# Six one-hot picked fields, layer 3 on VectorE, and a new order of the queues in a tiled CIN tower

## The chip, the cores and the metric

The kernel runs on one core of one Trainium2 chip. The metric is the device time of one execution in microseconds (us); before the change the median of three runs is 267.23 us (265.77 to 267.77). Engines are named as in the profile: PE is TensorE's matmuls and PEld its weight loads, DVE is VectorE, ACT is ScalarE, POOL is GpSimd, SP is SyncE. An engine name with a q (SPq, ACTq) is a DMA issue on that engine's queue.

## The reference

For each of 1024 rows, 26 embedding rows of 32 floats are looked up, one from each table. They pass a two-layer compressed interaction network (CIN), whose two outputs are summed over the 32 floats, and then a small tower:

```python
e = stack([tbl_f[ids[:, f]] for f in range(26)], axis=1)      # 1024 x 26 x 32
x1 = einsum('bik,bjk,hij->bhk', e, e, W1) + b1                # 128 maps
x2 = einsum('bik,bjk,hij->bhk', x1, e, W2) + b2               # 128 maps
z = sum(concat([x1, x2], axis=1), axis=-1)                    # 1024 x 256
h = maximum(concat([z, dense_ctx], 1) @ W_top1 + b_top1, 0)   # 512
h = maximum(h @ W_top2 + b_top2, 0)                           # 256
y = h @ W_top3                                                # 1024 x 1
```

All arithmetic is float32. Seven tables have 1000 rows each; the others have 1250 to 125000.

## The kernel before, in words

**Algebra.** Since the outputs are summed over the 32 floats, the kernel multiplies pairs of fields first and sums over the floats on PE. The 26 fields are two sets of 13, A and W. For each tile of 128 rows (8 tiles, t = 0 to 7) and each set, DVE forms all products of two fields of the set (`pairs`), and PE multiplies them by a block-diagonal copy of all 26 fields and a slot of ones (`bd`), which gives every sum over the 32 floats of three fields, and of two. ACT copies these from four PSUM banks (`ring`) to `prod`; SP's DMAs move parts of `prod` to spare rows, so that the next products use all 128 rows; `interactions` and `first_order` then multiply by `vt`, the combined weights of the two layers, into `z_ps`. Three layers of the tower follow.

**Combined weights.** Before tile 0, PE multiplies W2 with a folded W1 (`v`, 26 fills of a bank, line 1027), ACT copies each to SBUF, DVE adds up the entries that belong to the same products (`fold_a`, `fold_v`, line 602) and packs them (lines 642 and 646), and PE transposes them into `vt` (line 982) after tile 0's products.

**Embedding rows.** 21 fields of each tile are fetched by POOL with one indirect DMA each (line 445), back to back, as far ahead as the two buffers `emb` and `ids_now` let it. Five fields with 1000 rows (`PICKED`) are not fetched: their tables lie in SBUF as three bf16 parts, DVE compares the ids, which a DMA has spread over all partitions (`spread_ids`), with the row numbers (`choose`, line 501, eight instructions), PE multiplies the resulting one-hot matrices with the tables (`pick`, line 904), and DVE adds the three parts (`add_parts`, line 509).

**DVE for a tile** (`form_pairs`). For A, and then for W: a transpose into `xe` (line 554), one into `own` in PSUM (556), two short ones that repeat fields on both sides of `xe` (568), and four products (576). W's `bd` blocks are divided: ACT writes two of the four groups, DVE the other two, from `own`, between the transposes of W (line 563). For tile 0 ACT writes all four.

**PE for a tile t**, in this order: 32 matmuls of A's pairs; layer 1 of tile t-1; 32 of W's pairs; the 40 picks of tile t+1; layer 2 of t-1 (line 932); `interactions` of A (879); layer 3 of t-1 (939); `interactions` of W (879 and 885); `first_order` (893, 895). The next tile's A products wait for `pairs` of A, for `bd` from ACT and for `bd` from DVE.

**ACT for a tile:** eight copies of A's banks to `prod`, the ReLU of layer 1, eight copies of W's banks, four small DMA issues (line 747), the ReLU of layer 2 (761), A's four `bd` groups, layer 3's result (`empty_y`), W's two `bd` groups, and `z`.

**SP for a tile:** once A's banks are empty, three moves of A (409 to 411), the first seven first-order moves (399), then, once W's are empty, one move of W (416), three into `extra_sb` (419), six more first-order moves (399), and the ids of the next tile (369). `interactions` of W waits for one semaphore that counts 411, 416 and the three of 419.

The time order inside each engine is that of the code; nothing schedules it again.

## Time and profile before

| | us |
|---|---|
| median of three runs | 267.23 (265.77 to 267.77) |
| the profiled execution | 265.31 |
| its span, first to last instruction | 263.3 |
| PE busy | 234.1 (89%), 2277 matmul records |
| PEld busy | 220.1 (84%) |
| DVE busy | 172.3 (65%) |
| ACT busy | 157.5 (60%) |
| POOL busy | 169.6 (64%), 168 gathers |
| DMA, mean over the span | 62 GB/s |

A share of busy time is an average over three stages that have different limits: the preparation up to PE's first tile, the seven tiles that look alike, and the last tile with the end of the tower. Idle time of an engine matters only where another engine waits for it. The profiled execution took 2.0 us more than its span.

### The profile page before, as it was taken

The page shows a single profiled execution, that of the slowest core. Times are in us where ns is not written, and L with a number is a line of the kernel's source. Part 1 is how long each engine was busy: PE and PEld are TensorE (multiplying, and loading weights), DVE is VectorE, ACT ScalarE, POOL GpSimd, SP SyncE. Part 2 cuts the span into 40 slices and gives each one's busy share as a digit, 9 for nine tenths or more (in the row PEclk, how much of TensorE's full clock was granted, in tenths as well). Part 3 has the DMA queues.
Part 4 walks back from the last instruction along what each step waited for, and adds up shares of the span by engine and source line. Part 5 has one row for each costly group of instructions (what it writes and reads, how often), then busy time and mean ns, then how long its engine had stood idle before and what let it go on. Part 6 is the DMA issues. An engine that isn't in the chain of part 4 may idle for free. (4 is left out here: it accounts for less than half of the span.)

```text
span 263.3 us, 6079 instructions
## 1 busy us (share of the span) xinstructions
PE 234.1 (89%) x2277; PEld 220.1 (84%) x2277; DVE 172.3 (65%) x392; ACT 157.5 (60%) x293; POOL 169.6 (64%) x175
## 2 busy tenths in 40 slices
PE   0799608977999999998999999989999999999986
PEld 0456308976999899998999899979998999899985
DVE  7976989999890789078906991599259915950000
ACT  5366873739657465747674766476647664766313
POOL 2787777787777777777777777777777777100000
PEclk9999965999999999999999999999999999999999
DMA  7942100213312330233123312321332123002200
GB/s 255 358 170 59 15 12 14 48 36 61 67 24 59 71 67 15 68 68 71 12 68 66 68 14 67 66 67 15 68 65 63 18 67 62 18 2 54 55 8 1
DMA packets 16337, 16.21 MB, mean 62 GB/s; under 512 B 5577, under 2 KB 13801, under 8 KB 16194
## 3 DMA queue, kind: packets, MB, share of 16 engines
q1 hardware_dynamic: 9746, 11.82, 16.1%
q0 software_dynamic: 5376, 2.76, 8.0%
q10 hardware_dynamic: 1200, 1.43, 1.6%
q8 instruction: 9, 0.15, 0.2%
q14 instruction: 6, 0.05, 0.1%
HBM read 10.03 MB, written 0.00 MB: 38 GB/s over the span
## 5 line engine op out<-in xcount | busy, mean ns | idle before, releaser
L445 POOL DMA_INDIRECT emb<-in_tbl,ids_now x168 | 168.8, 1005 | 54.9 <-issue 50.9
L865 PE MATMUL ring<-bd,pairs 128*91 128x108 f32 (+1 forms) x1024 | 100.1, 260 | 13.3 <-issue 10.0
L865 PEld LDWEIGHTS ring<-bd,pairs 128*91 128x91 f32 (+1 forms) x1024 | 98.0, 168 | 14.9 <-issue 14.8
L722 ACT ACTIVATE prod<-ring 91x432 f32<-91x432 f32 (+1 forms) x128 | 67.4, 529 | 30.3 <-PE ring L865 29.8
L576 DVE TENSOR_TENSOR pairs<-own,xe 128x896 f32<-128x896 f32 (+1 forms) x64 | 54.1, 913 | 0.3
L722 ACT ACTIVATE bd<-xe 32x416 f32<-32x416 f32 x50 | 48.3, 966 | 9.5 <-DVE xe L554 7.9
L879 PE MATMUL z_ps<-prod,vt 128*128 128x128 f32 x416 | 49.7, 277 | 1.9 <-DMA extra_sb<-prod 1.1
L879 PEld LDWEIGHTS z_ps<-prod,vt 128*128 128x128 f32 x416 | 47.6, 192 | 3.8 <-issue 2.2
L509 DVE TENSOR_REDUCE emb<-h_ps 128x160 f32<-128x480 f32 x8 | 5.2, 656 | 51.1 <-PE h_ps L904 43.2
L501 DVE TENSOR_SCALAR chosen<-ids_across,row_of 125x640 bf16<-125x640 int32 x64 | 31.7, 566 | 0.0
L1027 PE MATMUL ring<-w1s,w2t 128*128 128x365 f32 x52 | 19.8, 539 | 8.9 <-DVE w1s L530 8.4
L1027 PEld LDWEIGHTS ring<-w1s,w2t 128*128 128x128 f32 x52 | 11.0, 220 | 15.9 <-issue 12.1
L761 ACT ACTIVATE h_sb<-h_ps,columns_sb 128x128 f32<-128x128 f32 x14 | 4.4, 364 | 23.5 <-PE h_ps L932 17.1
L722 ACT ACTIVATE v<-ring 128x365 f32<-128x365 f32 x26 | 12.4, 476 | 10.1 <-PE ring L1027 7.8
L602 DVE TENSOR_TENSOR v<-v 128x52 f32<-128x52 f32 (+19 forms) x100 | 16.6, 244 | 1.8 <-ACT v L722 1.7
L554 DVE STREAM_TRANSPOSE xe<-emb 128x416 f32<-128x416 f32 x16 | 14.7, 920 | 3.4 <-DMA emb<-in_tbl,ids_now 2.3
L911 PE MATMUL h_ps<-z_sb,wt_sb 128*128 128x128 f32 x112 | 16.1, 285 | 0.0
L754 ACT ACTIVATE h_sb<-h_ps,columns_sb 128x128 f32<-128x128 f32 x28 | 8.0, 368 | 11.7 <-PE h_ps L915 11.7
L904 PE MATMUL h_ps<-small,chosen 125*128 125x96 bf16 x320 | 14.9, 206 | 0.0
L911 PEld LDWEIGHTS h_ps<-z_sb,wt_sb 128*128 128x128 f32 x112 | 14.7, 192 | 0.0
L904 PEld LDWEIGHTS h_ps<-small,chosen 125*128 125x128 bf16 x320 | 14.5, 98 | 0.3 <-issue 0.2
L932 PE MATMUL h_ps<-h_sb,wt_sb 128*128 128x128 f32 x112 | 14.1, 279 | 0.0
(68 smaller groups left out, 158.3 us busy)
## 6 DMA issues: line engine op xcount, KB each, us to landing
emb<-in_tbl,ids_now POOLq DMA_INDIRECT x168
ids_across<-in_picked_ids SPq DMA_DIRECT2D x8, 320.0 KB, 3.7
extra_sb<-prod SPq DMA_DIRECT2D x24, 78.0 KB
prod<-prod SPq DMA_DIRECT2D x8, 175.5 KB
w2t<-in_L_rec_W SPq DMA_DIRECT2D x1, 1216.0 KB, 10.5
cross_sb<-prod SPq DMA_DIRECT2D x72, 6.5 KB
prod<-prod SPq DMA_DIRECT2D x8, 143.0 KB
wt_sb<-in_W_top SPq DMA_DIRECT2D x2, 512.0 KB, 12.6
```

The costliest lines, as they stand in the source:

```text
L445: pool.indirect_dma_start(out=emb[par][:, K * f:K * f + K], out_offset=None, in_=tables[f][:, :], in_offset=bass.IndirectOffsetOnAxis(ap=i ...
L501: last = nc.vector.tensor_scalar(chosen[0:CHUNK_ROWS, c, :, :].rearrange("p f s -> p (f s)"), ids_across[0:CHUNK_ROWS].rearrange("p f s -> ...
L554: nc.vector.transpose(view(xe, XE0[x], [(1, SETS[x]), (XE, NS)]), blocks).then_inc(xe_ready[x], 1)
L576: return nc.vector.tensor_tensor(view(pairs, ROW0[x] + r, [(NP, NS)] + rows), view(own, own0, [(SETS[x], NS)] + own_steps), view(xe, XE0[x ...
L602: return nc.vector.tensor_tensor(dst, dst, view(v, of, of_dims), ALU.add)
L722: return nc.scalar.activation(dst, src, ACT.Copy)
L865: mm = pe.matmul(tile_bank(t, m)[0:ROWS[x], u * NJ * NG:(u + 1) * NJ * NG], pairs[:, s, ROW0[x]:ROW0[x] + ROWS[x]], bd[par][:, s].rearrang ...
L879: pe.matmul(z_ps[:, 0:P], vt[:, (VT_A, VT_W)[x] + f, :], prod[:, x, FIRST_SLOT[1 - x] + f, :], start=(x, f) == (0, 0), stop=False)
L904: mm = pe.matmul(h1_ps[:, f * PARTS * K:(f + 1) * PARTS * K], chosen[0:CHUNK_ROWS, c, f, :], small[0:CHUNK_ROWS, c, f, :, :].rearrange("p ...
L911: return pe.matmul(dst, wt1_sb[:, k, P * c:P * c + P], z_sb[:, k, :], start=start, stop=stop)
L932: mm = pe.matmul(h2_ps[:, P * c:P * c + P], wt2_sb[:, k, P * c:P * c + P], h1_sb[:, k, :], start=k == 0, stop=k == C1 - 1)
L1027: pe.matmul(ring_of(n)[:, 0:NV], w2t[:, EARLY[n - V_FILL0], :], w1s[:, 0:NV], start=True, stop=True).then_inc(fills, 1)
```

## The change

- **Six fields are picked**, not five. Field 11 moves from the fetched ones; POOL fetches 20 fields per tile, `choose` compares 6 x 128 ids per instruction, and `pick` has 48 matmuls. The sixth field's parts do not fit beside layer 1's bank, so they go to columns 256 and up of `z_ps`, with a second reduction in `add_parts`; PE then waits for `picked` before `interactions`.
- **W's blocks between A's pairs.** In tiles 2 to 7 DVE makes W's transpose into `xe` and its two `bd` groups before A's last product, and copies them from `xe` (SBUF) where it took `own` (PSUM) before. W's transposes into `own` follow after A's last product. In tile 0 DVE also writes two of W's four groups.
- **Layers 2 and 3.** Layer 2 has batch rows on the partitions: 4 matmuls of 256 columns with `h1_sb` as weights, where there were 8 of 128. Layer 3 leaves PE and ACT: DVE adds the bias, and multiplies and sums in one instruction (`finish`). The result goes out per tile.
- **SP.** The ids of tile t+2 are spread in the middle of tile t's moves, after the first seven first-order moves, in place of tile t+1's at the end of the tile. The three moves into `extra_sb` have a semaphore of their own, `extra_in`, which PE waits for after the 13 `interactions` of W.
- **Start.** ACT clears both `bd` tensors (with the ones in place), rounds the tables to bf16 between its copies of `v`, and does the packing. `pick` of tile 0 stands before fill 13 where it stood before fill 17. DVE folds A's part after A's pairs of tile 0, and W's part before W's transposes.
- ACT packs in tile 0 and empties `vt` before its four DMA issues.

```diff
-PICKED = 5
+PICKED = 6
+BESIDE_H1 = 5
-PICK0_BEFORE = 17
+PICK0_BEFORE = 13
+ROUNDED_BEFORE = (1, 9)
...
+        def picked_parts(f0, f1):
+            n = (f1 - f0) * PARTS * K
+            if f0 < BESIDE_H1:
+                return h1_ps[:, f0 * PARTS * K:f0 * PARTS * K + n]
+            c = 2 * P + (f0 - BESIDE_H1) * PARTS * K
+            return z_ps[:, c:c + n]
...
-                if not last:
-                    sp.wait_ge(chosen_ready, t + 1)
-                    spread_ids(t + 1)
...
                 move_first_order(t, 0, 7)
+                if spread:
+                    sp.wait_ge(chosen_ready, t + 2)
+                    spread_ids(t + 2)
...
                     sp.dma_start(extra_sb[OWN * i:OWN * i + OWN, :, :],
-                                 prod[IN_W:CROSSED, 1, f:f + 3 * EXTRA - 2:3, :]).then_inc(packed_of_w, 16)
+                                 prod[IN_W:CROSSED, 1, f:f + 3 * EXTRA - 2:3, :]).then_inc(extra_in, 16)
...
-                    for g in range(BD_BY_SCALAR, NG):
-                        last = nc.vector.tensor_copy(bd_part(par, 1, g), own_fields(1)[K * g:K * g + K])
-                    last.then_inc(bd_by_vector, 1)
...
+            def fill_block_diagonal(t, par):
+                dve.wait_ge(xe_ready[1], t + 1)
+                dve.wait_ge(bd_cleared, 1 if isinstance(t, int) and t == 0 else 2)
+                for g in range(BD_BY_SCALAR, NG):
+                    last = nc.vector.tensor_copy(bd_part(par, 1, g), xe_part(1, g))
+                last.then_inc(bd_by_vector, 1)
...
                 products_of(x, HALF2 + d2 * N2, [(1, d2)], N1, [(1, d2)], N1 + d2, [(1, d2)])
+                if x == 0 and not first:
+                    gathers_landed(1, t, par)
+                    transpose_set(1, t, par)
+                    fill_block_diagonal(t, par)
                 products_of(x, CROSSED, [(N2, N1), (1, N2)], 0, [(1, N1), (0, N2)], N1, [(0, N1), (1, N2)]
                             ).then_inc(pairs_ready[x], 1)
+
+            def finish(t):
+                dve.wait_ge(h2_done, t + 1)
+                dve.wait_ge(bt2_wt3_in, 16)
+                nc.vector.tensor_tensor(h2_sum, h2_ps[:, 0:H2], bt2_wt3[:, 0:H2], ALU.add).then_inc(h2_added, 1)
+                dve.wait_ge(h2_added, t + 1)
+                nc.vector.scalar_tensor_tensor(h2_sum, h2_sum, 0.0, bt2_wt3[:, H2:2 * H2], ALU.max, ALU.mult,
+                                               accum_out=y_sb[:, bass.ds(t, 1)]).then_inc(y_ready, 1)
...
-            fold_a()
+            split_dense_weights()
             add_parts(0, 0)
             form_pairs(0, 0, 0)
-            split_dense_weights()
+            fold_a()
+            split_dense()
+            fold_w()
             form_pairs(1, 0, 0)
...
                     form_pairs(1, t + u, u)
+                    finish(t + (u - 2))
...
                 empty_products(t, FILLS, NFILL)
+                if first:
+                    n = ADDED_FILL0 + len(VT_OF_W)
+                    pack_w()
+                    empty_vt(ADDED_FILL0, n)
+                    pack_a()
+                    empty_vt(n, TILE1)
                 move_last_field(t)
-                if first:
-                    empty_vt(ADDED_FILL0, TILE1)
-
-                else:
-                    empty_h2(t - 1)
...
-                for c in range(C2):
-                    for k in range(C1):
-                        mm = pe.matmul(h2_ps[:, P * c:P * c + P], wt2_sb[:, k, P * c:P * c + P],
-                                       h1_sb[:, k, :], start=k == 0, stop=k == C1 - 1)
+                if not (isinstance(t, int) and t == 0):
+                    pe.wait_ge(y_ready, t)
+                for k in range(C1):
+                    mm = layer2_of(k)
...
                     layer2(t - 1)
+                if not last:
+                    pe.wait_ge(picked, t + 2)
                 interactions(t, 0)
-                if not first:
-                    layer3(t - 1)
                 interactions(t, 1)
```

The order on DVE in a tile of the loop, from the transpose of A's fields into `xe` to the first product of W, before:

```order
L554 STREAM_TRANSPOSE xe<-emb 128x13x32
L556 STREAM_TRANSPOSE own<-emb 128x13x32
L568 STREAM_TRANSPOSE xe<-emb 128x3x32 x2
L590 COPY pairs<-own 128x32x13
L576 TENSOR_TENSOR pairs<-own,xe 128x32x28
L576 TENSOR_TENSOR pairs<-own,xe 128x32x18
L576 TENSOR_TENSOR pairs<-own,xe 128x32x3
L576 TENSOR_TENSOR pairs<-own,xe 128x32x42
L554 STREAM_TRANSPOSE xe<-emb 128x13x32
L556 STREAM_TRANSPOSE own<-emb 128x13x32
L563 COPY bd<-own 32x32x13 x2
```

And the same place now, on from A's third product:

```order
L581 TENSOR_TENSOR pairs<-own,xe 128x32x3
L556 STREAM_TRANSPOSE xe<-emb 128x13x32
L576 COPY bd<-xe 32x32x13 x2
L581 TENSOR_TENSOR pairs<-own,xe 128x32x42
L560 STREAM_TRANSPOSE own<-emb 128x13x32
L564 STREAM_TRANSPOSE xe<-emb 128x3x32 x2
```

W's transpose into `xe` and the two `bd` copies have moved ahead of A's last product (42 pairs), W's transpose into `own` behind it.

The order on SP in one tile, of the moves from A's first to the next tile's, before:

```order
L409 DMA prod<-prod 22x1664
L410 DMA prod<-prod 1x16x104
L411 DMA prod<-prod 27x1664
L399 DMA prod<-prod 13x128
L399 DMA prod<-prod 10x128
L399 DMA prod<-prod 3x128
L399 DMA prod<-prod 13x128 x2
L399 DMA cross_sb<-prod 13x128 x3
L416 DMA prod<-prod 10x1664
L419 DMA extra_sb<-prod 39x4x128 x3
L399 DMA cross_sb<-prod 13x128 x6
L369 DMA ids_across<-in_picked_ids 128x640
```

And now, from the first-order moves on:

```order
L405 DMA cross_sb<-prod 13x128 x3
L375 DMA ids_across<-in_picked_ids 128x768
L427 DMA prod<-prod 10x1664
L430 DMA extra_sb<-prod 39x4x128 x3
L405 DMA cross_sb<-prod 13x128 x6
L410 DMA out_y<-v 128x1
```

The ids (now 768 columns) stand ahead of the move of W, of the three into `extra_sb` and of the last six first-order moves; a small store of one tile's result closes the tile.

On ACT in tile 0, between the last copy of a W bank and tile 1, before and now:

```order
L747 DMA extra_sb<-prod 11x128 x3
L747 DMA extra_sb<-prod 6x128
L722 ACTIVATE vt<-ring 128x512 x3
L722 ACTIVATE vt<-ring 128x128
L722 ACTIVATE vt<-ring 128x384
L722 ACTIVATE vt<-ring 123x128
L722 ACTIVATE vt<-ring 128x512 x3
L722 ACTIVATE vt<-ring 128x128
L722 ACTIVATE bd<-xe 32x32x13 x6
```

```order
L741 ACTIVATE v<-v 128x13x22
L741 ACTIVATE v<-v 128x13
L741 ACTIVATE vt<-ring 128x384
L741 ACTIVATE vt<-ring 123x128
L741 ACTIVATE vt<-ring 128x512 x3
L741 ACTIVATE vt<-ring 128x128
L799 DMA extra_sb<-prod 11x128 x3
L799 DMA extra_sb<-prod 6x128
L741 ACTIVATE bd<-xe 32x32x13 x6
```

The four DMA issues have moved from ahead of the copies of `vt` to behind them, right before the six `bd` copies of tile 1.

## Rows read from the trace of the kernel before

**Rows 1.** Tile 6: us, busy us of PE, PEld, DVE, ACT, POOL (instructions), clock, DMA.

```profile
204.15:230.54 26.39, 25.95 (x274) 25.39 (x275) 17.54 (x30) 16.66 (x32) 16.20 (x17) 1.00 0.21 40
```

**Rows 2.** PE in order of time (start, us, operation, idle before it): tiles 0, 1, 6, 7.

```profile
40.37 14.36 PE L865 MATMUL ring<-bd,pairs 128*105 128x108 f32 x128 [9.96 <-issue]
...
70.70 6.09 PE L865 MATMUL ring<-bd,pairs 128*105 128x108 f32 x64
...
218.29 1.87 PE L904 MATMUL h_ps<-small,chosen 125*128 125x96 bf16 x40
220.00 2.02 PE L932 MATMUL h_ps<-h_sb,wt_sb 128*128 128x128 f32 x16
221.85 3.07 PE L879 MATMUL z_ps<-prod,vt 128*128 128x128 f32 x26
224.84 0.60 PE L939 MATMUL h_ps<-h_sb,columns_sb 128*1 128x128 f32 x4
225.37 3.17 PE L879 MATMUL z_ps<-prod,vt 128*128 128x128 f32 x26
...
230.54 6.14 PE L865 MATMUL ring<-bd,pairs 128*105 128x108 f32 x64 [0.44 <-DVE bd L563]
```

**Rows 3.** DVE in order of time, between the picks of tile 7 and its products.

```profile
220.20 0.66 DVE L509 TENSOR_REDUCE emb<-h_ps 128x160 f32<-128x480 f32 x1 [8.36 <-PE h_ps L904]
...
227.00 0.92 DVE L554 STREAM_TRANSPOSE xe<-emb 128x416 f32<-128x416 f32 x1
227.76 0.65 DVE L556 STREAM_TRANSPOSE own<-emb 128x416 f32<-128x416 f32 x1
228.45 1.84 DVE L563 COPY bd<-own 32x416 f32<-32x416 f32 x2
```

**Rows 4.** Groups by form on DVE: line, out<-in, forms, count, busy us, mean ns.

```profile
L642 DVE COPY v<-v 128x351 f32<-128x351 f32 x1 | 0.3, 336 | 0.0
L642 DVE COPY v<-v 128x13 f32<-128x13 f32 x1 | 0.2, 171 | 0.0
L563 DVE COPY bd<-own 32x416 f32<-32x416 f32 x14 | 12.8, 917 | 0.3
```

**Rows 5.** SP's queue (ids, W's move in tile 6), the ids' landing, tile 7's chain.

```profile
201.16 0.52 SPq L369 DMA_DIRECT2D ids_across<-in_picked_ids  x1
...
219.36 0.72 SPq L416 DMA_DIRECT2D prod<-prod  x1
...
DMA to landing us min/median/max: 3.4/3.7/7.3
...
255.00 0.71 PE z_ps L893 x4
```

**Rows 6.** POOL: all gathers (ns min/median/max), then the three beside tile 2's `choose`.

```profile
L445 POOL DMA_INDIRECT emb<-in_tbl,ids_now x168: 940/944/2940, 5.6 to 224.3; - x168
...
L445 POOL DMA_INDIRECT emb<-in_tbl,ids_now x3 | 3.3, 1107 | 0.9 <-issue 0.9
```

**Rows 7.** Preparation and tile 0: DVE, PE and ACT in order of time, then two groups.

```profile
20.12 2.85 DVE L602 TENSOR_TENSOR v<-v 128x24 f32<-128x24 f32 x24 [1.73 <-ACT v L722]
24.85 0.66 DVE L509 TENSOR_REDUCE emb<-h_ps 128x160 f32<-128x480 f32 x1 [1.89 <-PE h_ps L904]
...
35.50 0.90 DVE L554 STREAM_TRANSPOSE xe<-emb 128x416 f32<-128x416 f32 x1 [0.95 <-DMA emb<-in_tbl,ids_now]
...
44.70 8.33 DVE L602 TENSOR_TENSOR v<-v 128x24 f32<-128x24 f32 x50
...
60.77 1.61 PE L982 MATMUL ring<-ident,v 128*128 128x128 f32 x13 [0.21 <-ACT vt L722]
...
55.31 3.69 ACTq L747 DMA_DIRECT2D extra_sb<-prod  x4
...
L722 ACT ACTIVATE bd<-xe 32x416 f32<-32x416 f32 x50 | 48.3, 966 | 9.5 <-DVE xe L554 7.9 <-issue 1.2
L501 DVE TENSOR_SCALAR chosen<-ids_across,row_of 125x640 bf16<-125x640 int32 x64 | 31.7, 566 | 0.0
```

More of the change, by code:

```diff
@@ L206, in emptied_s_at, with dlrm_kernel @@
     return fills_before(t) + m + 1
-def dlrm_kernel(nc, dense, ids, picked_ids, tables, small_tables, wt1, wt1_dense, wt2, columns, w1, w2, out):
+def dlrm_kernel(nc, dense, ids, picked_ids, tables, small_tables, wt1, wt1_dense, wt2, columns, bt2_and_wt3, w1, w2, out):
     DD, BATCH = dense.shape
@@ L581, in form_pairs @@
             def form_pairs(x, t, par, last=False):
-                transpose_set(x, t, par)
+                first = isinstance(t, int) and t < 2
+                if x == 0:
+                    gathers_landed(0, t, par)
+                    dve.wait_ge(picked, t + 1)
+                    dve.wait_ge(bd_ready, t)
+                    dve.wait_ge(pairs_ready[1], t)
+                    transpose_set(0, t, par)
+                else:
+                    dve.wait_ge(pairs_ready[0], t + 1)
+                if first and x == 1:
+                    gathers_landed(1, t, par)
+                    transpose_set(1, t, par)
+                transpose_own(x, t, par)
+                if first and x == 1:
+                    fill_block_diagonal(t, par)
                 if x == 1 and not last:
@@ L717, in _ @@
                 form_pairs(1, t, t % 2, last=True)
+                finish(t - 2)
+            for t in range(NT - 2, NT):
+                finish(t)
         @block.scalar
@@ L774, in last_mlp @@
                                          bias=bt1_sb[:, c:c + 1]).then_inc(last_h1_out, 1)
-                act.wait_ge(h2_done, NT)
-                for c in range(C2):
-                    nc.scalar.activation(h2_sb[:, c, :], last_h2_ps[c][:, 0:P], ACT.Relu,
-                                         bias=bt2_sb[:, c:c + 1]).then_inc(last_h2_out, 1)
-                empty_y(NT - 1)
             def empty_z(t):
@@ L1079 @@
     out = nc.dram_tensor("out_y", (batch, 1), F32, kind="ExternalOutput").ap()
-    dlrm_kernel(nc, dense, ids, picked_ids, tables, small_tables, wt1, wt1_dense, wt2, columns, w1, w2, out)
+    dlrm_kernel(nc, dense, ids, picked_ids, tables, small_tables, wt1, wt1_dense, wt2, columns, bt2_and_wt3, w1, w2, out)
     r = run_bass_kernel_spmd(nc, [arrays], core_ids=[0])
```

241 lines of the change are left out of this document (117 added, 124 removed).

## Prediction

> **What bounds the kernel now.** I read the busy time by stretch first, then PE's timeline for idle time, then the timelines of DVE, SP and POOL in one tile. PE has 25.95 us of its own in tile 6's 26.39 [rows 1]; the gap of 0.44 stands ahead of the next tile's products, released by DVE's `bd` copies [rows 2]. Between the products of tile 1 (70.70) and of tile 7 (230.54) lie six tiles in 159.84 us, 26.64 each [rows 2]. So PE and a DVE chain are almost level: from the first reduction after the picks (220.20) to the next products (230.54) the chain takes 10.34 us [rows 2, 3], and PE has 9.9 us of other work meanwhile. POOL is level too: 21 gathers of 0.944 us with 0.30 between them are 26.2 us, and the three beside `choose` take 1.107 [rows 6], which makes 26.7. That is why the mean lies above tile 6's 26.39. Three things must therefore get shorter together.
>
> **A tile of the loop.** I work out when the next products could start, as each of four limits has it.
>
> *PE's own work.* Added: 8 picks at (220.00 - 218.29)/40 = 0.043 us, 0.34. Removed: layer 3, 0.53 (224.84 to 225.37). Layer 2 took 1.85 (220.00 to 221.85) [rows 2]; its columns are as many as before, in half the instructions, so I take 0.1 off (bounds: nothing, and 0.2). 25.95 + 0.34 - 0.53 - 0.1 = **25.66**.
>
> *DVE's chain.* From 26.39 [rows 1]: the picks end 0.34 later. The second reduction has a fifth of the first one's 0.66 [rows 3]; I take 0.2 (0.13 to 0.3). W's transposes into `xe` and `own` took 1.45 ahead of the `bd` copies (227.00 to 228.45); only the first is left, in full 0.92 [rows 3], so -0.53. A's last product and the `bd` copies only change places. The two `bd` copies cost 1.84 [rows 3], and they now read SBUF in place of PSUM. No row has that form. A copy with both ends in SBUF takes 336 ns for 351 elements and 171 for 13 [rows 4]: 0.49 ns per element and 0.165 fixed. The copy from PSUM takes 917 ns for 416 [rows 4], 1.8 ns per element beside the same fixed part. The ends are thus 0.37 us and 0.92 us each; ACT's copy of this very pattern from `xe` takes 0.966 [rows 7], so the pattern itself, one element in four written, is dear. I take half the part that grows, 0.54 each, -0.75 for two. Sum: 26.39 + 0.34 + 0.2 - 0.53 - 0.75 = **25.65**; with copies as slow as now, 26.4; with the fastest, 25.3.
>
> The Trainium skill (VectorE: DVE Perf Modes, section on what auto-detection checks) gives the reason for such a halving: an fp32 copy with source and destination in SBUF and an even outermost dimension runs on two ports, from PSUM it cannot. By that rule the chain is the 25.65, without it the 26.4. The rows for `v` agree with the two-port rate; no row shows it for a destination of every fourth element.
>
> *SP.* In tile 7, where SP's queue was the end of everything, first order starts 24.46 us after the products (255.00 - 230.54) [rows 2, 5]; the six matmuls take about 0.7. The ids' issue, 0.52 and a gap of 0.04, now stands in the middle of this chain [rows 5], while before it was behind it, in slack. 24.46 + 0.56 + 0.7 = **25.7**. The small store of a result stands between tiles, where SP has 9 us to spare.
>
> *POOL.* 20 gathers are 24.9 us; four of them beside a longer `choose` and one beside the `bd` copies add 0.16 each: **25.8**, and POOL starts with a lead of two gathers, so it need not be the end. The Trainium skill (SBUF — State Buffer, section on the two separate sides) says that a two-port DVE instruction locks GpSimd out for its whole length, and the other way round. Read strictly, each `bd` copy could wait for a gather of 0.94, and the halved copies would be worth nothing. The measured lengthening beside `choose`, 0.16 per gather [rows 6], speaks against such long waits.
>
> The limits lie within 0.2 of each other. Since any one may be late (the issues of SP vary, DMA landings too), I take 25.85 per tile: six tiles save 6 x (26.64 - 25.85) = **4.7 us**. Covered work: `finish` (two instructions of 256 elements, under 1 us) and the wider `choose` (31.7/64 = 0.495 each now [rows 7], x 1.2 at most, +0.8 for eight) fall in DVE's idle 8.4 us before the reduction [rows 3]. Without that cover they would cost 1.7 per tile. ACT loses two ReLUs and `empty_y`, and waits for others anyway. The new wait for `picked` on PE ends 1.1 us after the picks, beneath layer 2's 1.7. The wait for layer 2's result in `finish` stands ahead of `choose` on DVE; layer 2 is by then most of a tile old.
>
> **Up to tile 1.** The DVE no longer clears `bd` or splits the tables alone, so I let PE's fills start 0.6 earlier, and give 0.5 of it back for ACT's roundings of the tables between its copies of `v` (bounds 0 and 2: the ring of four banks covers most of a rounding). The picks of tile 0 stand four fills and three transposes earlier, an estimate of 3.5. The first reduction comes at 24.85 - 0.6 - 3.5 + 0.34 + 0.5 = 21.6 [rows 7]. A's pairs take 6.8 (28.4), then now `fold_a` 2.85, the split of the dense features 1.2, `fold_w` 2.85 again [rows 7]: 35.3. Before, W's transposes began at 35.50, when the gathers landed [rows 7]; those land 1.25 earlier (34.2) and no longer decide. Then three transposes, 1.9, and DVE's `bd` copies, 1.1: 38.4, against 40.37 [rows 2], since ACT's four blocks (4 x 0.966 [rows 7]) are divided. PE has then idled some 8 us in place of 10, and as before starts cold.
>
> From there: W's pairs 3.4, `choose` 4.6, two folds of 26 instructions at (8.33 - 2.85) each [rows 7]: 38.4 + 0.1 + 3.4 + 4.6 + 11.0 = 57.5. ACT packs, 0.6, PE turns A's part, 1.6 [rows 7], ACT copies the last, 0.4: 60.1. Now ACT issues its four DMAs, 3.1 to 3.7 [rows 7], and only then writes the six `bd` blocks of tile 1, 6 x 0.966 = 5.8 [rows 7]. That gives 69.3 for tile 1's products against 70.70: **-1.4**, though PE would be ready at 67.6. The gain of tile 0 is partly lost here, to ACT's queue.
>
> **The end.** Tile 7 has no ids in SP's chain, so it stays at 24.46. After it, layer 2 on half the instructions, two DVE instructions for two ReLUs, layer 3 and a copy: about **-0.3** (bounds: -0.8 and +0.3, for a store from 128 partitions of 4 bytes each).
>
> **Sum.** 4.7 + 1.4 + 0.3 = 6.4. Against the profiled execution (265.31, its span 263.3 and 2.0 around it) that is 258.9. That execution lay 1.9 under the median of the runs shown, 267.23, so for a median I say 267.23 - 6.4 = **260.8**.
>
> **Rivals.**
> - *The `bd` copies are no faster* (the pattern limits them, or GpSimd's gathers do). The chain gives 26.4, PE and SP are slack; six tiles save 1.4, tile 1 starts at 70.2 (0.5 saved), the end 0.3: 2.2, or **265.0**. For it: ACT takes 0.966 for the same pattern. Against it: the rows of `v`. 0.22.
> - *PE alone limits*, with SP's landings on time and POOL ahead: 25.6 per tile, 6.2 saved, and tile 1 at 68.8: 8.4 in all, **258.8**. 0.12.
> - *The ids block W's moves* (the other side). 384 KB of ids are queued right ahead of the move of W. That move is issued at 219.36 - 204.15 = 15.2 now, 15.8 then, and PE wants it at 225.37 - 204.15 = 21.2, then 20.9 [rows 2, 5]. The ids take 3.7 us to land in the median, 7.3 at worst [rows 5]. If the move lands behind them, at 15.2 + 3.7 + 1 = 19.9, there is 1 us to spare; at 7.3 it is 2.6 late, on five tiles. It decides the sign from 1.3 us of delay per tile on; at 2.6 it costs 13 and the time is **268 to 270**. Against it: the median; 7.3 is the longest of eight landings. 0.10.
> - *The gain is not there*, as ACT's longer queue in tile 0 and a late first reduction make tile 1 start at 71 to 72 and the tiles keep 26.4: **267**. 0.06.
>
> The forecast has 0.50. The likely cases reach from 258.8 to 265.0; the slower ones are the 2 in 10 left out, with the lowest values: range **258.5 to 265.8**. A measurement of this kernel can tell about 1%, 2.7 us, from no change. Faster by more: the forecast, the PE case and a third of the first rival, 0.70. Within: the rest of that rival and most of the last, 0.19. Slower: 0.11.
>
> **What would show it.** Right: products 25.7 to 26.0 apart from tile 2 on; DVE's `bd<-xe` form near 0.54 us; PE's gap ahead of first order, from `cross_sb`, under 0.3; gathers back to back and at least a microsecond ahead; tile 0's products at 38 to 39, tile 1's at 69 to 70, released by ACT's `bd`. Wrong: `bd<-xe` at 0.9; a wait of `interactions` of W for `prod<-prod`; DVE waiting for gathers; tile 0 at 40 or later because DVE's folds moved ahead of W's transposes.

## The result, and the profile after

The changed kernel takes **276.22 us** in the median of four runs (275.64 to 282.94), the kernel before 266.50 (265.51 to 267.77, four runs). The ratio is **1.0355, 95% interval 1.0288 to 1.0421**: slower, where 260.8 was forecast (range 258.5 to 265.8), with a chance of 0.70 for faster. The ratio and its interval leave out executions in a slower state of the chip, such as the one of 282.94. The profiled execution took 276.3, its span 274.3; the forecast for such an execution was 258.9.

The timeline of PE in the changed kernel (start, us, operation, idle before it): products of A in tiles 0, 1, 4, 6 and 7, three first orders, layer 1 of the last tile. It answers to [rows 2].

```profile
40.09 14.40 PE L913 MATMUL ring<-bd,pairs 128*105 128x108 f32 x128 [8.61 <-DVE bd L576]
71.48 6.16 PE L913 MATMUL ring<-bd,pairs 128*105 128x108 f32 x64 [1.40 <-issue]
...
150.63 6.09 PE L913 MATMUL ring<-bd,pairs 128*105 128x108 f32 x64
...
176.41 0.71 PE L942 MATMUL z_ps<-prod,vt 128*128 128x128 f32 x4 [1.01 <-DMA cross_sb<-prod]
...
203.46 6.08 PE L913 MATMUL ring<-bd,pairs 128*105 128x108 f32 x64
...
231.59 0.71 PE L942 MATMUL z_ps<-prod,vt 128*128 128x128 f32 x4 [2.24 <-DMA cross_sb<-prod]
...
232.36 7.74 PE L913 MATMUL ring<-bd,pairs 128*105 128x108 f32 x64
...
258.51 0.71 PE L942 MATMUL z_ps<-prod,vt 128*128 128x128 f32 x4 [1.83 <-DMA cross_sb<-prod]
...
259.81 3.68 PE L960 MATMUL ring<-z_sb,wt_sb 128*128 128x128 f32 x16
```

Read by stages against the forecast: tile 1 starts at 71.48 instead of 69.3 (+2.2). Tiles 1 to 6 take 160.88 instead of 6 x 25.85 = 155.1 (+5.8); five of them 26.40 in the mean, the sixth 28.90. From tile 7's products to the end are 41.94 us instead of 32.46 (+9.5). The three make 17.5, and 276.3 - 258.9 is 17.4.

The last stage first. SP's queue and DVE's last instruction of the changed kernel, in order of time:

```profile
257.37 9.14 SPq L410 DMA_DIRECT2D out_y<-v  x3
...
266.07 0.08 DVE L630 DVE_READ_ACCUMULATOR v<-v 128x1 f32 x1
```

The kernel before, SP's queue at its end:

```profile
261.62 0.29 SPq L427 DMA_DIRECT2D out_y<-v  x1
```

The result of tile 7 is there at 266.15 and the last store is issued at once. The span ends at 274.3: **8.1 us for 512 bytes**, one row of 4 bytes from each of 128 partitions. Before, 4 KB from one partition were stored in 263.3 - 261.62 = 1.7 us. That is +6.4. The rest is PE at its lower clock, some 3.3: the products took 7.74 for some 6.1, layer 1 3.68 for 2.05, each behind a wait for a landing, 2.24 and 1.83.

The busy time by stretch in the changed kernel (us of PE, PEld, DVE, ACT, POOL, instructions; granted clock; DMA share; GB/s):

```profile
126.00:128.00 2.00, 2.00 (x24) 2.00 (x23) 2.00 (x4) 1.48 (x3) 1.70 (x2) 1.00 0.84 14
...
202.00:204.00 2.00, 1.31 (x12) 1.31 (x13) 1.76 (x5) 0.31 (x2) 1.39 (x3) 1.00 0.98 11
...
234.00:236.00 2.00, 2.00 (x13) 2.00 (x12) 0.91 (x4) 0.82 (x2) 0.00 (x0) 0.50 0.00 0
```

The first two stretches lie behind stores in the loop: the DMA share is 0.84 and 0.98 while only 14 and 11 GB/s are moved. Behind the other two stores of tiles 2 to 5 it rises to 0.77 and 0.76. The share adds up the time of packets (in e3, below, it reaches 2.61 in one stretch), so it says that packets stay long in the engines. They are not the store's own: at the very end of the execution, while the last store is waited for, it is 0.00 to 0.04. At 234 the granted clock is 0.50, the lower level (1.2 GHz), after PE had stood 2.24 us for a landing.

ACT in tile 6, in order of time:

```profile
208.10 0.53 ACT L741 ACTIVATE prod<-ring 105x432 f32<-105x432 f32 x1 [0.21 <-issue]
212.20 0.53 ACT L741 ACTIVATE prod<-ring 105x432 f32<-105x432 f32 x1 [3.57 <-remote]
213.24 0.53 ACT L741 ACTIVATE prod<-ring 105x432 f32<-105x432 f32 x1 [0.50 <-remote]
```

ACT stands 3.57 and 0.50 us in the middle of eight like copies, for something that the profile doesn't know. The chain of waits runs through it: the moves of A start late, SP's last six first-order moves are issued 22.19 us after the products (225.65 - 203.46), 19.16 in tile 5, and PE then waits 2.24 for them. Nothing of the kind is in the trace before.

### The profile page after: what moved, and what is told of

Same layout as the page of the kernel before. It is cut to its first block, busy times and chain, and to the rows that moved or that the text cites. A ratio compares the mean times of both kernels' runs of the same rounds, so it can differ in the third digit from the quotient of the medians.

```text
span 274.3 us, 6059 instructions
## 1 busy us (share of the span) xinstructions
PE 233.3 (85%) x2245; PEld 221.1 (81%) x2245; DVE 175.8 (64%) x409; ACT 158.0 (58%) x280; POOL 160.8 (59%) x167
## 3 DMA queue, kind: packets, MB, share of 16 engines
q0 software_dynamic: 5120, 2.63, 13.2%
## 4 chain that ended last, share of the span: by engine, by line
SPq 40%; PE 23%; DMA 5%; issue 4%; ACT 2%; another core or an unknown queue 2%; DVE 1%; DVEq 0%
SPq L405 25%; PE ring L913 15%; SPq L430 6%; DMA cross_sb<-prod 5%; PE z_ps L927 2%; PE z_ps L942 2%; SPq L416 2%; SPq L427 2%; SPq L418 2%; ACT prod L741 1%; SPq L417 1%; PE ring L960 1%; SPq L375 1%; DVE v L636 1%
## 5 line engine op out<-in xcount | busy, mean ns | idle before, releaser
L462 POOL DMA_INDIRECT emb<-in_tbl,ids_now x160 | 160.0, 1000 | 52.1 <-issue 48.1
L913 PE MATMUL ring<-bd,pairs 128*91 128x108 f32 (+1 forms) x1024 | 101.8, 262 | 10.5 <-DVE bd L576 8.6
L913 PEld LDWEIGHTS ring<-bd,pairs 128*91 128x91 f32 (+1 forms) x1024 | 100.0, 171 | 11.4 <-issue 11.4
L741 ACT ACTIVATE bd<-xe 32x416 f32<-32x416 f32 x48 | 46.6, 970 | 28.7 <-DVE xe L556 17.7
L503 DVE TENSOR_SCALAR chosen<-ids_across,row_of 125x768 bf16<-125x768 int32 x64 | 39.1, 680 | 2.6 <-DMA ids_across<-in_picked_ids 2.1
L1069 PEld LDWEIGHTS ring<-w1s,w2t 128*128 128x128 f32 x52 | 10.2, 207 | 17.4 <-issue 13.2
L628 DVE TENSOR_TENSOR v<-h_ps,v 128x256 f32<-128x256 f32 x8 | 3.3, 418 | 29.4 <-PE h_ps L987 29.4
L636 DVE TENSOR_TENSOR v<-v 128x52 f32<-128x52 f32 (+16 forms) x100 | 16.9, 245 | 0.2
L741 ACT ACTIVATE z_sb<-z_ps 128x128 f32<-128x128 f32 x8 | 2.2, 277 | 24.3 <-PE z_ps L944 24.2
L987 PE MATMUL h_ps<-wt_sb,h_sb 128*128 128x256 f32 x64 | 15.6, 386 | 0.0
L806 ACT ACTIVATE h_sb<-h_ps,columns_sb 128x128 f32<-128x128 f32 x28 | 8.0, 368 | 10.0 <-PE h_ps L964 10.0
```

Source lines behind the costliest of these rows:

```text
L462: pool.indirect_dma_start(out=emb[par][:, K * f:K * f + K], out_offset=None, in_=tables[f][:, :], in_offset=bass.IndirectOffsetOnAxis(ap=i ...
L503: last = nc.vector.tensor_scalar(chosen[0:CHUNK_ROWS, c, :, :].rearrange("p f s -> p (f s)"), ids_across[0:CHUNK_ROWS].rearrange("p f s -> ...
L636: return nc.vector.tensor_tensor(dst, dst, view(v, of, of_dims), ALU.add)
L741: return nc.scalar.activation(dst, src, ACT.Copy)
L913: mm = pe.matmul(tile_bank(t, m)[0:ROWS[x], u * NJ * NG:(u + 1) * NJ * NG], pairs[:, s, ROW0[x]:ROW0[x] + ROWS[x]], bd[par][:, s].rearrang ...
L1069: pe.matmul(ring_of(n)[:, 0:NV], w2t[:, EARLY[n - V_FILL0], :], w1s[:, 0:NV], start=True, stop=True).then_inc(fills, 1)
```

## The experiments

All ratios are against the kernel before, run beside it on the same chip, where it had medians of 265.7 to 266.3. One execution of each kernel was profiled.

### One store of 32-byte rows (e1_one_store)

The eight stores go, one at the end writes 128 rows of 32 bytes.

```diff
-                store_result(t - 2)
-                sp.dma_start(out[bass.ds(t * P, P), :], y_sb[:, bass.ds(t, 1)])
+                sp.wait_ge(y_ready, NT)
+                sp.dma_start(out.rearrange("(p t) o -> p (t o)", t=NT), y_sb)
```

> The changed kernel, but the eight stores of 128 rows x 4 bytes are one store at the end, of 128 rows x 32 bytes (all eight results of a row together). Theory A, the small stores: they cost the end (8.1 us from the last issue to the end of the span, where the kernel before had 1.7), ACT's stop of 3.6 us in tile 6 and, through it, the half clock in tile 7 (1.6). Then tile 6 takes 26.4 in place of 28.9, the end shrinks by 5 to 6, and the time is near 266.5, 9 to 10 below the changed kernel. Theory B, the stop and the half clock come from ACT's and DVE's changed code: tile 6 keeps 28.9, only the end shrinks, and the time is 270 to 271.

Measured: 265.61 us (10 runs), ratio **0.9944 [0.9903, 0.9984]**. SP's queue at the end:

```profile
261.77 0.36 SPq L410 DMA_DIRECT2D out_y<-v  x1
```

The span ends at 263.6: 1.8 us for eight times the bytes in as many rows. The kernel is level with the one before, as the first theory had it, and ACT's stop and the slow products of tile 7 have gone too (6.17).

### One store of 512-byte rows (e2_row_store)

PE turns the results, DVE copies them, and eight rows of 512 bytes are stored.

```diff
+                pe.transpose(z_ps[0:NT, 0:P], y_sb, ident[:]).then_inc(y_turned, 1)
+            nc.vector.tensor_copy(y_rows[:], z_ps[0:NT, 0:P]).then_inc(y_out, 1)
+                sp.dma_start(out.rearrange("(t p) o -> t (p o)", p=P), y_rows[:])
```

> As the run with one store, but PE turns the eight result columns into eight rows first, DVE copies them from PSUM, and one store writes eight rows of 512 bytes. Theory A: the turn and the copy add 0.8 us to the end, the store is as fast as before the change (1.7); 265.5 to 267. If 32-byte rows are nearly as slow as 4-byte ones, this run is 4 to 5 us under the one with 32-byte rows. Theory B: 269 to 270.

Measured: 267.84 us (10 runs), ratio 1.0046 [1.0008, 1.0084]. The end of PE, DVE and SP in order of time:

```profile
264.24 0.27 PE L1009 MATMUL z_ps<-ident,v 128*8 128x128 f32 x1 [0.99 <-DVE v L630]
264.56 0.28 DVE L738 COPY y_rows<-z_ps 8x128 f32<-8x128 f32 x1 [0.37 <-PE z_ps L1009]
264.86 0.33 SPq L412 DMA_DIRECT2D out_y<-y_rows  x1
```

The store takes 266.5 - 264.86 = 1.6 us. Rows of 32 bytes are thus as good as rows of 512 within 0.2 us, and the turn, 0.7 us, is not worth it. The rest of the 2.2 us between the medians of e1 and e2 is not the store: in the profiled executions e2 began tile 1 at 74.61 where e1 did at 73.32, and its layer 1 took 3.12 for 2.05.

### The stores alone, in the kernel before (e3_before_columns)

Seven stores of 128 adjoining 4-byte rows are added: six in the loop, one behind the result.

```diff
+                if t >= 2:
+                    sp.dma_start(column_out[bass.ds(t * P, P), :], zero[:]).then_inc(columns_done, 16)
             sp.dma_start(out.rearrange("b o -> o b"), y_sb).then_inc(out_done, 16)
+            sp.dma_start(column_out[bass.ds(0, P), :], zero[:]).then_inc(columns_done, 16)
```

> The kernel before, with seven added stores of 128 rows x 4 bytes (a column of zeros to a tensor of its own): one at the end of SP's moves of tiles 2 to 7, one behind the result. Theory A: the end grows by 6 us, and one or more tiles lose 1 to 4 us: 273 to 277. Theory B: the stores alone do not stop any engine, and an added store behind the result costs under 1: 267 to 268.

Measured: 272.99 us (4 runs), ratio 1.0261 [1.0199, 1.0322]. SP's queue at the end:

```profile
260.81 0.28 SPq L432 DMA_DIRECT2D out_y<-v  x1
261.14 0.35 SPq L433 DMA_DIRECT2D column_out<-zero  x1
```

The span ends at 268.6, 7.5 us behind the last issue. The loop's tiles kept their length here (PE's products at 70.97 and 229.67, six tiles in 158.7), so in the kernel before the six stores inside were covered. The first theory was right on the end, and wrong on the tiles. That the changed kernel was hurt by them because a DMA landing ends each of its tiles is argued, not shown.

### All eight at the end (e5_columns_at_end)

```diff
-                store_result(t - 2)
-            for t in range(NT - 2, NT):
+            for t in range(NT):
                 store_result(t)
```

> The changed kernel with all eight stores of 128 rows of 4 bytes issued one behind the other once the last tile's result is there, and none in the loop. Theory A (a store of 4-byte rows holds the DMA engines for microseconds; in the loop it disturbs what runs beside it, at the end it is waited for): tile 6 loses its 2.5 us and its stop of ScalarE, tile 7 its half clock (1.65), so products of tile 7 start at 229.8 to 231 instead of 232.4 and the last reduction ends at 261.5 to 262.5 instead of 266; behind it eight stores lie where one cost 8.1. If they go through the DMA engines one after the other at 7 us each, the span is above 310; if a store's time is that of a landing which several share, it is 262 + 9 to 12 = 271 to 274. Theory B (the stops of tile 6 and the half clock have nothing to do with the stores and come with the higher DMA load of the ids and moves): the last reduction still ends at 265 to 266.5, and the span is 274 or more.

Measured: 273.25 us (4 runs), ratio 1.0205 [1.0080, 1.0330]. SP and DVE at the end:

```profile
256.51 7.62 SPq L410 DMA_DIRECT2D out_y<-v  x8
...
263.68 0.08 DVE L629 DVE_READ_ACCUMULATOR v<-v 128x1 f32 x1
```

Seven stores stand in the queue from 256.5 on, the eighth is issued at 263.8 and the span ends at 272.1: 8.3 us, as for one. Tiles 1 to 6 take 156.65 (75.59 to 232.24) instead of 160.88, without ACT's stop. This divides the cost of the stores: 4.2 us in tiles 1 to 6 and the slow products of tile 7 in the loop, 6.4 at the end. Of the 4.2, 3.6 are tile 6 alone (28.90 and 25.27), the one with ACT's stop; the five tiles ahead of it lost 0.6 together. The median of e5 is only 3.0 below the changed kernel's, since its preparation was slower with the same code: the profiled execution began tile 1 at 75.59, 4.1 later.

### What makes the small rows slow (e8, e9, e11, e12)

e8 puts the added rows of e3 512 bytes from each other, e11 16 bytes; e12 makes the rows 16 bytes long and lets them adjoin. e9 is the changed kernel with all its stores in place and a result laid out so that a store's rows lie 32 bytes apart.

```diff
e8 +    sp.dma_start(column_out[:, t:t + 1], zero[:], ...)        # column_out 128 x 128
e11 +   sp.dma_start(column_out[t, :, 0:1], zero[:], ...)         # column_out 8 x 128 x 4
e12 +   sp.dma_start(column_out[t], zero[:])                      # zero 128 x 4
e9 +    sp.dma_start(out.rearrange("(p t) o -> p (t o)", t=NT)[:, t:t + 1], y_sb[:, bass.ds(t, 1)], ...)
```

> The kernel before with seven added stores of 128 rows of 4 bytes as in the run with added columns, but each row goes 512 bytes from the next instead of 4 bytes. The added stores write zeros that are no output. Theory A (what costs is the size of a row: 4 bytes are slow wherever they go): as with adjoining rows, the last store ends 7 to 8 us behind its issue, the whole 271 to 274. Theory B (what costs is that 4-byte rows adjoin and wait for each other's part of memory; rows of 32 bytes did not show it): the last store ends within 2 to 2.5 us, span 262.5 to 264.5, the whole 266 to 268.

> The changed kernel with its eight stores where they are, each of 128 rows of 4 bytes, but the result laid out so that a store's rows lie 32 bytes from each other (the eight tiles' values of a partition adjoin instead). Theory A (rows of 4 bytes that adjoin in one store are what costs; the added columns 512 bytes apart were as cheap as none): the last store ends 1.7 to 2.2 us behind its issue, tile 6 and tile 7 have no stop and no half clock from it, and the kernel takes what it takes with one store of 32-byte rows, 265 to 267. Theory B (32 bytes apart are still within one block that memory reads and writes as a whole, and only far-apart rows escape): the end still costs 3 us or more and the whole is 269 to 276. Theory C (stores of any kind inside this kernel's loop disturb its ids and moves): the end is short, but tiles 6 and 7 are long, 268 to 272.

> The kernel before with the seven added stores of 128 rows of 4 bytes, each row 16 bytes from the next. They write zeros that are no output. Theory A (rows written into the same block of 32 bytes wait for each other, and 4-byte rows that adjoin put eight into one such block): two rows share a block, and the last store costs between the 1.8 us of rows far apart and the 7.5 of adjoining ones, 2.4 to 4. Theory B (it is adjoining rows that cost, whatever the block): 1.8 us as with rows 512 bytes apart, the whole within 1 us of before. Theory C (the block is 64 bytes or more, and rows 32 bytes apart escaped for another reason): 5 us or more.

> The kernel before with seven added stores of 128 adjoining rows of 16 bytes. They write zeros that are no output. Theory A (rows that share a block of 32 bytes wait for each other): two rows share a block, as with rows of 4 bytes 16 bytes apart, so the last store costs the same as there, 2.4 to 4 us. Theory B (adjoining is what costs, in proportion to the number of rows): 7 to 8 us as with adjoining rows of 4 bytes. Theory C (only rows of 4 bytes are slow, and only if they adjoin): 1.8 us.

| rows of one store | from last issue to the end | time, ratio |
|---|---|---|
| 128 x 4 B, adjoining (e3) | 7.5 | 272.99, 1.0261 [1.0199, 1.0322] |
| 128 x 4 B, 16 B apart (e11) | 2.0 | 266.89, 1.0026 [0.9978, 1.0074] |
| 128 x 4 B, 32 B apart (e9, changed kernel) | 1.8 | 266.01, 1.0006 [0.9965, 1.0047] |
| 128 x 4 B, 512 B apart (e8) | 1.8 | 267.20, 1.0042 [0.9994, 1.0091] |
| 128 x 16 B, adjoining (e12) | 2.2 | 266.36, 1.0019 [0.9972, 1.0066] |

The last issues of e8, of e11 and of e12, each from SP's queue; the spans end at 263.9, 265.7 and 264.0:

```profile
262.06 0.35 SPq L433 DMA_DIRECT2D column_out<-zero  x1
```

```profile
263.67 0.35 SPq L433 DMA_DIRECT2D column_out<-zero  x1
```

```profile
261.79 0.35 SPq L433 DMA_DIRECT2D column_out<-zero  x1
```

And e9 by stretch, two of the windows shown of the changed kernel:

```profile
126.00:128.00 2.00, 2.00 (x24) 2.00 (x23) 2.00 (x4) 1.42 (x3) 1.69 (x2) 1.00 0.11 16
...
234.00:236.00 2.00, 2.00 (x21) 2.00 (x20) 0.00 (x0) 0.64 (x2) 0.00 (x0) 1.00 0.00 0
```

With its rows apart, the same store leaves the DMA share at 0.11 instead of 0.84. Whose packets those are shows in the share of the queue that POOL's gathers go through, over the whole execution, first the changed kernel, then e9:

```profile
q0 software_dynamic: 5120, 2.63, 13.2%
```

```profile
q0 software_dynamic: 5120, 2.63, 7.2%
```

The same 5120 packets stay twice as long. In the six other runs of the changed kernel that have no adjoining 4-byte rows in the loop, e1, e2 and e4 to e7, it is 6.5% to 6.7%. So while such a store is under way, the gathers' packets are held up. e9 starts tiles 0 and 1 at 40.08 and 71.49, like the changed kernel; then come 156.63 us for six tiles (160.88) and 33.98 for the last stage (41.94): 12.2 less in the profiled executions, 10.2 in the medians. **It takes both, rows of 4 bytes and rows that adjoin:** 128 rows of 4 bytes are cheap when they lie apart, and 128 adjoining rows of 16 bytes are cheap too. One number orders all the runs, the distance from the start of one row to the next: 4 bytes is dear, 16 and more are cheap, whatever the row holds. Distances between 4 and 16 were not tried. My theory of blocks of 32 bytes, in which rows wait for each other, foretold 2.4 to 4 us for two rows to a block; 2.0 and 2.2 lie just under that, which speaks against it but does not rule out a small effect of this kind. Why 128 rows 4 bytes apart are so dear stays open.

The Trainium skill (DMA: Bandwidth & Descriptors, Specifications) says that transfers below 512 B make the DMA engine read, modify and write. That rule puts rows of 4, 16 and 32 bytes in one class; the trace parts them by where they lie. The Trainium skill (Collectives: The Full Stack, Rules for kernel authors) gives 32-byte alignment of a buffer as what prevents a read-modify-write. e1, whose rows are so aligned, agrees with it. But e9's last store, whose rows start 28 bytes behind a multiple of 32, is as cheap (1.8 us), and so nearly are e11 and e12, where every second row starts 16 bytes off. So no run here shows that alignment decides.

### The ids behind the moves (e4_ids_last, e6_one_store_ids_last)

e4 is e2, and e6 is e1, with the ids of tile t+2 issued after the last first-order move of tile t.

```diff
                 move_first_order(t, 0, 7)
-                if spread:
-                    sp.wait_ge(chosen_ready, t + 2)
-                    spread_ids(t + 2)
...
                 move_first_order(t, 7, NW)
+                if spread:
+                    sp.wait_ge(chosen_ready, t + 2)
+                    spread_ids(t + 2)
```

> As the run with rows of 512 bytes, but the ids of tile t+2 are spread behind the last first-order move of tile t, not in the middle. In the changed kernel PE waited 0.7 to 1.0 us in each of tiles 1 to 5 for the last first-order move, and the ids' issue (0.56) stands ahead of it. If SP's queue sets the tile, each of five tiles gets 0.5 shorter: 2 to 3 us under the run with 512-byte rows, about 263.5. If the landing, not the issue, is what is late, the two are equal.

> One store of 128 rows of 32 bytes at the end, and the ids of the tile after next spread behind the last first-order move. Both parts were measured alone or with the turn on TensorE: the ids at the end of the tile took 5.3 us off (267.8 to 262.5), the store without the turn 2.2 us (267.8 to 265.6), of which 0.8 was seen in the turn itself. If they add up (theory A): 260.5 to 262, span 258.5 to 259.5, with tile periods of 25.4 to 25.8. If half of the 2.2 was noise of placement (theory B): 261.7 to 262.5. If ids at the end of the tile only helped because the turned kernel's tiles were out of step: 265 or more.

Measured: e4 262.54 us, 0.9870 [0.9788, 0.9952], against e2's 267.84; e6 263.65 us, 0.9878 [0.9761, 0.9994], against e1's 265.61. In the profiles six tiles fall from 156.95 to 153.97 and from 157.76 to 153.56. So the ids in mid-tile cost 0.5 to 0.7 us in each tile, as a mean over six. The rest of the 5.3 us between the medians of e2 and e4 lies outside these tiles: e2's profiled execution began tile 1 1.7 later (74.61 and 72.95), and its layer 1 was slow. SP's queue in tile 4 of the changed kernel:

```profile
165.77 0.52 SPq L375 DMA_DIRECT2D ids_across<-in_picked_ids  x1
...
169.78 4.78 SPq L405 DMA_DIRECT2D cross_sb<-prod  x6
```

The same in e4, and PE's first order there, which no longer waits:

```profile
169.15 4.78 SPq L407 DMA_DIRECT2D cross_sb<-prod  x6
173.97 0.52 SPq L377 DMA_DIRECT2D ids_across<-in_picked_ids  x1
...
175.20 0.62 PE L944 MATMUL z_ps<-prod,vt 128*128 128x128 f32 x4
```

The two tile 4s begin at 150.63 and 150.60. e6 missed its expected 260.5 to 262. Layer 1 of its last tile, behind a wait of 1.92 for the last move, in the timeline of PE:

```profile
251.83 0.71 PE L940 MATMUL z_ps<-prod,vt 128*128 128x128 f32 x4 [1.92 <-DMA cross_sb<-prod]
...
253.41 3.22 PE L958 MATMUL ring<-z_sb,wt_sb 128*128 128x128 f32 x16
```

The same 16 matmuls take 2.05 in e4, behind a wait of 1.76. So the lower clock at the very end comes without any 4-byte row, and adding up medians left it out. From tile 7's products to the end e6 took 34.49 us and e4 32.98, though e4 also turns its results; tile 1 and the six tiles differ by less than half a microsecond. So the 1.1 us between the medians of e4 and e6 go with the clock at the end, as far as one profile of each can tell.

### The table's rest before the comparisons (e7_rounding_first)

```diff
-            choose(0, 0, CHUNKS // 2)
             subtract_part(0)
+            choose(0, 0, CHUNKS // 2)
```

> As the kernel with one store and the ids last, but VectorE takes the table's first rest (subtract, 1.8 us) before it compares the first half of ids. Theory A: TensorE's stall of 2.9 to 3.4 us in the fold's products comes from ScalarE's wait for that rest, which stood behind VectorE's wait for the ids (2.0) and four comparisons (2.6). With the rest first it is there at 11.1 instead of 13.9, ScalarE rounds at once, TensorE's stall is under 1 us, and tile 0 starts 1.5 to 2.8 us earlier (40.0 to 38.8 from 41.6), the whole 259 to 260. Theory B: the table is taken up by the picks, which wait for the comparisons anyway, and these end at the same time or later: then the gain in the fold is lost at the picks and the whole is within 0.5 of the kernel without this edit.

Measured: **259.00 us** (258.52 to 259.66, 4 runs), ratio 0.9704 [0.9607, 0.9802]. The preparation of the changed kernel, then of e7, DVE, ACT and PE in order of time:

```profile
9.56 2.51 DVE L503 TENSOR_SCALAR chosen<-ids_across,row_of 125x768 bf16<-125x768 int32 x4 [2.08 <-DMA ids_across<-in_picked_ids]
...
13.82 1.53 ACT L741 ACTIVATE small<-prod 125x1536 bf16<-125x1536 f32 x1 [4.25 <-DVE prod L496]
...
15.86 5.14 PE L1069 MATMUL ring<-w1s,w2t 128*128 128x365 f32 x16 [3.43 <-ACT v L741]
...
23.08 0.66 DVE L513 TENSOR_REDUCE emb<-h_ps 128x160 f32<-128x480 f32 x1 [3.37 <-PE z_ps L953]
```

```profile
7.35 10.78 PE L1067 MATMUL ring<-w1s,w2t 128*128 128x365 f32 x26 [7.35 <-DVE w1s L533]
...
9.15 1.76 DVE L494 TENSOR_TENSOR prod<-prod,small 125x1536 f32<-125x1536 f32 x1 [1.83 <-ACT small L739]
...
10.95 1.53 ACT L739 ACTIVATE small<-prod 125x1536 bf16<-125x1536 f32 x1 [1.53 <-DVE prod L494]
...
21.43 0.66 DVE L511 TENSOR_REDUCE emb<-h_ps 128x160 f32<-128x480 f32 x1 [2.12 <-PE z_ps L951]
```

DVE waited for the ids with the subtraction behind it; ACT waited for the subtraction with the copies of `v` behind it; PE waited for a free bank. With two calls exchanged, PE does 26 fills without a gap, and tile 0 starts at 38.39 instead of 41.66 in e6, 3.3 us earlier. Another 2.0 come at the end, where e7's layer 1 took 2.05 and e6's 3.22 (32.47 and 34.49 from tile 7's products on), while e7's six tiles were 1.2 longer. Part of the gain at the start was the clock, too. e6 by stretch:

```profile
18.00:20.00 2.00, 2.00 (x4) 1.13 (x4) 1.60 (x3) 0.63 (x2) 1.69 (x2) 0.50 0.42 115
```

After its stall, 2.00 long, the fills ran at 1.2 GHz (granted 0.50) in e6; the changed kernel, whose stall was longer (3.43), had 1.00 in the same stretch and eight matmuls instead of four. That is why e6 began tile 0 1.6 us later than the changed kernel (41.66 and 40.09).

### First-order moves on two queues (e10_moves_on_two_queues)

In the last tile three of the last six moves are issued by ACT.

```diff
-                move_first_order(sp, 7, NW)
+                move_first_order(sp, 7, 10 if t == NT - 1 else NW)
                 move_last_field(t)
+                if last:
+                    move_first_order(act, 10, NW)
```

> The kernel with one store, ids last and the rest first, and in the last tile alone three of the last six first-order moves are issued by ScalarE, behind its four, instead of SyncE. Theory A (SyncE's queue sets the end: TensorE waits 1.76 us for the last of these moves): SyncE's last issue starts at its 243.1 + 2 x 0.78 = 244.7 instead of 247.1, ScalarE's at 242.6 + 2 x 0.8 = 244.2, TensorE's first order starts when its own work ends, at 247.3 instead of 249.0, and the whole is 1.6 to 1.8 us shorter, 257.2 to 257.6. Theory B (two queues that issue at once slow each other, or the landing takes longer than 1.9 with both): half of that or nothing, 258 to 259.

Measured: **257.37 us** (257.22 to 257.52, 4 runs), ratio **0.9683 [0.9659, 0.9707]**, faster than both kernels. First order of the last tile in e7, then the queues and first order in e10:

```profile
249.04 0.71 PE L940 MATMUL z_ps<-prod,vt 128*128 128x128 f32 x4 [1.76 <-DMA cross_sb<-prod]
```

```profile
242.22 2.41 ACTq L390 DMA_DIRECT2D cross_sb<-prod  x3
243.45 2.41 SPq L390 DMA_DIRECT2D cross_sb<-prod  x3
...
247.32 0.61 PE L942 MATMUL z_ps<-prod,vt 128*128 128x128 f32 x4
```

The wait of 1.76 is gone, and with it a place where the clock fell in e6. From tile 7's products to first order are 247.32 - 224.18 = 23.14 instead of 24.51; the medians differ by 1.6. The two were run on different chips, so that small difference rests on the profile.

## Why the prediction was wrong

**The step that failed is the end**: "about -0.3 (bounds: -0.8 and +0.3, for a store from 128 partitions of 4 bytes each)". The last stage took 41.94 us instead of 32.46. The store cost +6.4, and PE's lower clock another 3.3; of that, the 1.6 of the products went with the stores in the loop, while a slow layer 1 is seen without adjoining 4-byte rows too (3.12 in e2, 3.22 in e6, 3.01 in e9, for 2.05), so the stores don't explain it. The bound of +0.3 had no row behind it; the only store of the trace was one of 4 KB from one partition, as unlike the new one as can be, and I let it bound the cost from above. With wider rows and a fast layer 1 the step would have stood: e7's last stage is 257.0 - 224.53 = 32.47, the forecast 32.76 - 0.3 = 32.46. e9, with rows apart and a slow layer 1, took 33.98.

**"The small store of a result stands between tiles, where SP has 9 us to spare"** failed in the same way. SP's issue did fit, 0.52 us. What I did not ask is what the store would do to packets of other queues, which share the DMA engines. It held up the gathers' (13.2% for 7.2%), and tiles 1 to 6 took 4.2 us more than without such stores (e5) or with their rows apart (e9). No engine waited for a late gather, though, and how the stores cost the tiles is open for most of it: 3.6 of the 4.2 come with ACT's stop in tile 6, which is in the changed kernel's trace and in none of the others. So it went with the adjoining rows, but one trace shows it, and what ACT waited for no trace tells.

**A tile of the loop** was forecast at 25.85 and took 26.40 in tiles 1 to 5. PE's work, DVE's chain and POOL were sized well: `bd<-xe` took 1.13 for two, layer 2 1.8, gathers were not waited for. Rows of DVE, POOL and PE in the changed kernel:

```profile
94.55 1.13 DVE L576 COPY bd<-xe 32x416 f32<-32x416 f32 x2
...
94.36 0.95 POOL L462 DMA_INDIRECT emb<-in_tbl,ids_now  x1 [0.30 <-issue]
...
87.67 1.96 PE L987 MATMUL h_ps<-wt_sb,h_sb 128*128 128x256 f32 x8
```

That answers the first rival: the copies took 0.56 us each where 0.54 was forecast and 0.92 had been the time from PSUM. It also answers the fear that copies and gathers shut each other out: the two copies ran while a gather was under way, neither was longer for it, and the gathers' mean is 1.000 us, 1.005 before.

SP's term was short. It gave first order 24.46 + 0.56 = 25.02 us after the products; in tiles 1 to 5 it came after 25.51 to 25.78, the most in tile 4 (176.41 - 150.63). There the issues stood within 0.1 of where I had put them, and first order began 1.85 after the last of them, 1.14 in tile 7, from where I had the 24.46 [rows 5]; in tile 3 it was the issues that came late. It isn't the gathers alone, which don't run in tile 7: in e4's tile 4 they run, and first order begins 1.27 after the last issue without a wait. Why landings vary so stays open. But the trace before held a longer case than tile 7. In its tile 1, whose products began at 70.70, PE waited for the same landing until 25.87 us after them:

```profile
96.57 0.71 PE L893 MATMUL z_ps<-prod,vt 128*128 128x128 f32 x4 [0.28 <-DMA cross_sb<-prod]
```

The ids' 0.56 fits e4 and e6, and with the ids behind the moves six tiles take 154.74 in e7, 25.79 each. The rival in which SP decides was not among mine: I had the ids block W's move by their bytes, which no run showed, not their issue by its place.

**Up to tile 1**: "0.5 of it back for ACT's roundings (bounds 0 and 2)" was a stall of 3.43. The ring does cover a rounding; it does not cover a rounding that waits for DVE, which waits for the ids. The first reduction came at 23.08 instead of 21.6, tile 0 at 40.09 instead of 38.4. In e7, without that stall, they come at 21.43 and 38.39. The prediction's sign for "tile 0 at 40 or later" thus came true for another reason than the one that it named: the folds ahead of W's transposes took what they had been given. From tile 0 on the path was as described: 31.4 us to tile 1, forecast 30.9, and ACT's six `bd` blocks behind its four DMA issues release the products.

**The sum** of the mistakes: 10.2 us for the adjoining rows (276.22 to e9's 266.01), 2.0 for the ids (e1 to e6), 4.7 for the rest behind the comparisons and its clock (e6 to e7). These are differences of medians taken on different chips, so each is good to about a microsecond. What is left is e7's 259.0, and its profiled execution, 259.06, lies beside the 258.9 of the sum. That is partly luck: the sum held 0.56 per tile for ids in mid-tile, and e7 has them at the end. The terms for what the change computes held; those for where it stores and waits did not. None of the four rivals was the mechanism. The one for slower had its chance from a transfer with rows; the transfer without a row had none.

## What to carry to other kernels

Keep the 4-byte rows of one store to HBM from adjoining: gather results in SBUF and store 16 bytes or more per partition, or spread the rows; such a store ended in about 2 us where adjoining 4-byte rows took 8. A transfer is to be priced on the shared DMA engines and by its landing, not only by its place in a queue, and an unseen form has no upper bound in the row of a very different one. When an engine gets a wait for a load, what stands behind it should be what nobody else needs: exchanging two calls on VectorE started the first tile 3.3 us earlier, half of it through the clock.

## What the runs showed of the hardware that was not expected

- A store of 128 adjoining 4-byte rows takes 7.5 to 8.3 us to the end of the span, the same rows 16, 32 or 512 bytes apart 1.8 to 2.0, adjoining rows of 16 and 32 bytes 2.2 and 1.8. The distance from one row's start to the next orders them: 4 bytes is dear, 16 and more are cheap.
- Eight such stores in one queue, issued over 7.3 us, end as soon after the last issue as one (8.3 against 8.1), so they overlap.
- While such a store is under way, packets of other queues stay longer in the DMA engines: those of the gathers 13.2% of the engines' time in the changed kernel, 6.5% to 7.2% without adjoining 4-byte rows in the loop.
- A float32 copy of 416 elements to every fourth place took 0.56 us with both ends in SBUF and 0.92 from PSUM, beside a running gather that it neither delayed nor waited for.
- The last of the first-order moves landed from 1.2 to 1.85 us after its issue in like tiles of one execution; the cause is open.
- After a wait of 1.8 to 3.4 us PE's granted clock fell to 0.50 in some executions and stayed at 1.00 in others, in the preparation (tile 0 at 40.09 and, in e5, at 42.83 with the same code ahead of it) and at the end (layer 1 2.05 or 3.22). The length of the wait did not decide it: at the end the clock held after 2.07 in e5 and fell after 1.82 in e9.
